# Attention set beside the end of stage one, a re-ordered join of stages three and four, and 64-row cosine tiles

### What does this kernel compute?

```python
# first layer, attention
qq = einsum('bnsd,ndq->bnsq', Q, Wc2q) + bc2q      # 8 features a head; kq likewise
dots = einsum('bnsq,bntq->bnst', qq, kq)
fid = dots / maximum(qn[..., :, None] * kn[..., None, :], EPS_COS)   # cosines
qw = fid * (1.0 + 0.1 * sin(fid * pi))
cw = einsum('bnsd,bntd->bnst', Q, K) / sqrt(HD)
probs = softmax(0.5 * qw + 0.5 * cw); heads = einsum('bnst,bntd->bnsd', probs, V)
...
# first layer, feed-forward (512-token chunks in the kernel)
out = einsum('bsh,dh->bsd', silu(x @ wg.T) * (x @ wu.T), wd)
...
# second layer, recurrence over the 1024 positions of a batch
dt = softplus(mixed @ dt_W + dt_b); bt = tanh(mixed @ b_W + b_b); ct = tanh(mixed @ c_W + c_b)
decay = exp(dt * a); state = decay * state + dt * bt * mixed
y = (ct * state + d_skip * mixed) * sigmoid(gate)
x2 = x + y @ out_W + out_b
```

### What does the change do?

- Attention: the cosine tiles hold eight of the nine products of planes (low with low is left out) in 64 rows, once in each half of the partitions, and each half serves one 512-key chunk. A head needs 12 loads for this instead of 6. No rows are cleared.
- The first pair's loads are issued beside the end of stage one, the tiles lie where stage one doesn't write, the flag is made inside the last step of stage one, and the meeting is dropped; only the first exponential phase waits for the last stores. V loads and output stores go to GpSimd's queue. The stage-three weights are loaded ahead of the last pair instead of the first.
- Join: most of the last chunk's feed-forward and its output normalization stand behind or among the steps of the first batch's recurrence; the meeting is dropped.

```diff
+            for c in range(2):
+                for rep, n in enumerate((3, 3, 2)):
+                    at = 64 * c + rep * 24
+                    sp.dma_start(fq[hh][at:at + n * NQ, :], ...
+                    sp.dma_start(fk[hh][at:at + n * NQ, :], ...
...
-                            last = pe.matmul(bank(2 * (u % 2) + c), fq[hh][:, st * P:(st + 1) * P],
-                                             fk[hh][:, c * 512:(c + 1) * 512], start=True, stop=True)
+                            last = pe.matmul(bank(2 * (u % 2) + c), fq[hh][64 * c:64 * c + 64, st * P:(st + 1) * P],
+                                             fk[hh][64 * c:64 * c + 64, :], start=True, stop=True)
...
+            for r in range(2):
+                sp.wait_ge(s_st[r], 96 * 2)
+            load_f(sp, 0, 0)
             step1_sp(B - 1, 0)
+            load_f(sp, 0, 1)
             step1_sp(B - 1, 1, ahead=False)
+            for hh in range(2):
+                load_c(sp, 0, hh)
...
-            meet(sp, 1)
...
-            for a in fq + fk:
-                pool.memset(a, 0.0).then_inc(rows_cleared, 1)
...
 (VectorE, the join)
+            def chain_dve():
+                scan_dve(0, 0)
+                states_dve(0, 0)
+                ffn_dve(B - 1, 1, 1, 3)
+                gate_dve(0, 0)
+
-            ffn_dve(B - 1, 1, 0, HT)
+            ffn_dve(B - 1, 1, 0, 1)
             conv_dve(0, 0)
+            first_dve(0, 1, before_last=chain_dve)
+            ffn_dve(B - 1, 1, 3, 5)
+            mix_dve(0, 0)
+            ffn_dve(B - 1, 1, 5, HT)
             out_dve(B - 1, 1)
-            scan_dve(0, 0)
-            first_dve(0, 1)
-            states_dve(0, 0)
-            gate_dve(0, 0)
-            mix_dve(0, 0)
-            meet(dve, 3)
...
 (TensorE, the join)
-            ffn_up(B - 1, 1, 0, 1)
             pe.wait_ge(w5_in, W5_IN)
             router_pe()
-            ffn_up(B - 1, 1, 1, 2)
+            pe.wait_ge(act_pre, now(5, 2 * B - 1, 5))
             pe.wait_ge(prep5_act, 1)
             turn_first_pe(0, 0)
-            ffn_up(B - 1, 1, 2, 3)
+            ffn_up(B - 1, 1, 0, 1)
             inner_pe(0, 0)
-            ffn_up(B - 1, 1, 3, HT)
-            ffn_down(B - 1, 1, 0, TPC)
             gates_pe(0, 0)
             scan_pe_1(0, 0)
             scan_pe_2(0, 0)
+            ffn_up(B - 1, 1, 1, 5)
             mix_pe(0, 0)
-            meet(pe, 3)
+            ffn_up(B - 1, 1, 5, HT)
+            ffn_down(B - 1, 1, 0, TPC)
```

More of the change, by code:

```diff
@@ L140, in build_program @@
         o = 2048
-        logits = take(UNITS * S).rearrange("p (u n) -> p u n", u=UNITS)
         fq = [take(S // 2).bitcast(BF16) for _ in range(2)]
-        fk = [take(S // 2).bitcast(BF16) for _ in range(2)]
+        fk = [take(S // 4).bitcast(BF16) for _ in range(2)]
         qs = [take(S).bitcast(BF16).rearrange("p (a n) -> p a n", a=2) for _ in range(2)]
@@ L147, in build_program @@
         sn = [take(S) for _ in range(2)]
+        assert o <= R3 - 8 * S
+        logits = take(UNITS * S).rearrange("p (u n) -> p u n", u=UNITS)
         pT = [take(ST * 4 * P).rearrange("p (t n) -> p t n", t=ST) for _ in range(2)]
@@ L156, in build_program @@
         share = take(S)
+        o += S // 2
         prefetched = o
@@ L333, in build_program @@
         act_a = sem("act_a")
+        act_c = sem("act_c")
         act_b = sem("act_b")
@@ L423, in load_f @@
             gh = 2 * g + hh
[L424 to L428, removed]
+            for c in range(2):
+                for rep, n in enumerate((3, 3, 2)):
+                    at = 64 * c + rep * 24
+                    sp.dma_start(fq[hh][at:at + n * NQ, :],
+                                 fq_planes[0:n, bass.ds(gh, 1), :, :].rearrange("l o d n -> l (o d) n")).then_inc(f_in[hh], 16)
+                    sp.dma_start(fk[hh][at:at + n * NQ, :],
+                                 fk_planes[rep, bass.ds(gh, 1), :, c * 512:(c + 1) * 512].rearrange("o d n -> (o d) n").partition_broadcast(n)).then_inc(f_in[hh], 16)
         def load_c(sp, g, hh):
@@ L510, in _, with pair_sp @@
                     load_norms(0, hh)
[L512 to L519, removed]
+            def pair_sp(g, last=False):
                 for hh in range(2):
@@ L536, in pair_sp @@
                         load_c(sp, g + 1, hh)
[L537 to L545, removed]
+            pair_sp(0)
+            with sp.Fori(1, PAIRS - 1) as g:
+                pair_sp(g)
             for dst, src in ((w1, rows(t["L0_attn_W1"])), (w2, rows(t["L0_attn_W2"])), (wm, rows(t["L0_attn_Wm"])),
@@ L554, in _ @@
                 sp.dma_start(wqoT[:, k, NQ:NQ + 1], t["L0_attn_bqo"][k * P:(k + 1) * P].unsqueeze(1)).then_inc(w3_in, 16)
-            pair_sp(0, first=True)
-            with sp.Fori(1, PAIRS - 1) as g:
-                pair_sp(g)
             pair_sp(PAIRS - 1, last=True)
-            store_att(PAIRS - 1)
-            sp.wait_ge(att_out, 16 * (PAIRS + 1))
-            meet(sp, 2)
+            sp.wait_ge(att_out, 16 * PAIRS)
+            meet(sp, 1)
             for dst, src in ((wo, rows(t["L0_attn_Wo"])), (bo_b, t["L0_attn_bo"].partition_broadcast(P)),
@@ L681, in _ @@
                                pattern=[[-1, P]], channel_multiplier=1).then_inc(s_const, 1)
-            meet(pool, 1)
-            for a in fq + fk:
-                pool.memset(a, 0.0).then_inc(rows_cleared, 1)
+            for r in range(2):
+                pool.wait_ge(s_st[r], 96 * (B + 1))
+                pool.wait_ge(vs_out[r], 64 * (B + 1))
             pool.memset(fold, 0.0).then_inc(fold_made, 1)
@@ L692, in _, with load_v, store_att @@
                                    pattern=[[-1, HD]], channel_multiplier=1).then_inc(fold_made, 1)
-            meet(pool, 2)
+            def load_v(g):
+                pool.dma_start(v_pair, v_pairs[bass.ds(g, 1)].rearrange("o (t p) d -> p (o t) d", p=P)).then_inc(v_in, 16)
+            def store_att(g):
+                pool.wait_ge(att_made, 2 + 2 * g + 2)
+                pool.dma_start(att_pairs[bass.ds(g, 1)].rearrange("o (t p) d -> p (o t) d", p=P), att_s).then_inc(att_out, 16)
+            load_v(0)
+            with pool.Fori(1, PAIRS) as g:
+                pool.wait_ge(pv_made, 4 + 4 * g)
+                load_v(g)
+                store_att(g - 1)
+            store_att(PAIRS - 1)
+            meet(pool, 1)
             pool.memset(ones, 1.0).then_inc(prep_c, 1)
@@ L761, in scan_pool_1 @@
                 n = 2 * i + r
-                pool.wait_ge(act_a, now(15, n, 9))
+                pool.wait_ge(act_a, now(13, n, 9))
                 pool.wait_ge(dve_a, now(15, n, 6))
@@ L774, in scan_pool_2 @@
                     pool.wait_ge(dve_a, now(15, n, 10 + k))
-                    pool.wait_ge(act_a, now(15, n, 14 + k))
+                    pool.wait_ge(act_c, now(2, n, 1 + k))
                     pool.tensor_tensor(ct[:, k], ct[:, k], state[:, k], ALU.mult).then_inc(pool_a, 1)
@@ L808, in _ @@
             pool.memset(xpad[:, :, S + 1:S + 2], 0.0).then_inc(prep5, 1)
-            for r in range(2):
[L810 to L815, removed]
+            ffn_pool(B - 1, 0)
+            pool.wait_ge(w5_in, W5_IN)
+            first_pool(0, 1)
+            scan_pool_1(0, 0)
+            scan_pool_2(0, 0)
+            ffn_pool(B - 1, 1)
+            pool.wait_ge(dve_out, now(5, 2 * B - 1, 5))
+            for r in range(2):
+                pool.wait_ge(x_out[r], 16 * (B + 1))
+            pool.wait_ge(zero_in, 16 * (E + 1))
             pool.iota(x_token.bitcast(I32), [[P, TILES]], base=0, channel_multiplier=1).then_inc(const6, 1)
@@ L985, in _ @@
             sines_act(0, prev=False)
+            for r in range(2):
+                act.wait_ge(s_st[r], 96 * (B + 1))
+                act.wait_ge(vs_out[r], 64 * (B + 1))
             exp_act(0, prev=False)
@@ L1067, in rates_act @@
                 act.wait_ge(prep5_act, 3)
-            act.sem_inc(act_a, 15)
+            act.sem_inc(act_a, 13)
+            act.sem_inc(act_c, 2)
             act.sem_inc(act_b, 6)
@@ L1111, in steps_act @@
                 act.activation(l, l, ACT.Exp).then_inc(act_a, 1)
-                act.wait_ge(act_a, now(15, n, 12))
+                act.wait_ge(act_a, now(13, n, 10))
                 act.activation(l, l, ACT.Ln, bias=1.0).then_inc(act_a, 1)
@@ L1134, in scaled_act @@
             def scaled_act(i, r):
+                if i == 0 and r == 0:
+                    for c in range(2):
+                        act.wait_ge(x_out[c], 16 * (B + 1))
                 act.wait_ge(pe_b, now(8, 2 * i + r, 1))
@@ L1180, in _ @@
             decay_act(0, 0)
-            meet(act, 3)
+            scan_act_2(0, 0)
+            ffn_act(B - 1, 1, 1, HT)
             for i in range(B // 2 - 1):
@@ L1282, in unit_dve, with flags_dve @@
                 dve.sem_inc(s_sq, 1)
+            def flags_dve():
+                flags = step(flag_made, [0])
+                dve.wait_ge(norms_made, 2 * 2 * B)
+                flags(dve.tensor_reduce(low_norm, fp(1024, 2 * B * H * ST), AX.X, ALU.min))
```

(54 more changed lines are left out.)

52 lines of the change are left out of this document (17 added, 35 removed).

### What did one profiled run look like?

The page is one execution under the profiler, slowest core; times in us unless marked ns, Lnnn a source line. Parts: engine busy times, 40 slices in busy tenths (PEclk is TensorE's granted clock), DMA queues, the critical chain, the costliest instruction groups (busy, mean ns, idle before and its releaser), DMA issues.

```text
span 2221.4 us, 29474 instructions
## 1 busy us (share of the span) xinstructions
PE 1825.9 (82%) x8694; PEld 1065.1 (48%) x8787; DVE 1415.4 (64%) x2541; ACT 1114.5 (50%) x1619; POOL 313.3 (14%) x224
## 2 busy tenths in 40 slices
PE   7974799999999999998589999893888785639883
PEld 5651345555555555554455556552454544425551
DVE  4875688888888888885357667734475646211113
ACT  3554799999999999996111111122414140111113
POOL 0000000000000000000112111103332635322232
PEclk9985999999999999999689999996999797859997
DMA  4653321112111111110700110100010201023345
GB/s 123 179 144 89 100 70 60 58 59 65 64 61 64 61 64 62 65 61 15 214 19 24 43 47 9 48 19 0 19 38 22 75 17 55 27 94 96 96 100 165
DMA packets 184124, 149.47 MB, mean 67 GB/s; under 512 B 89415, under 2 KB 155839, under 8 KB 184068
## 3 DMA queue, kind: packets, MB, share of 16 engines
q1 hardware_dynamic: 175716, 140.15, 20.5%
q0 software_dynamic: 7680, 8.56, 2.0%
q10 hardware_dynamic: 672, 0.07, 0.0%
HBM read 94.44 MB, written 54.44 MB: 67 GB/s over the span
## 4 chain that ended last, share of the span: by engine, by line
PE 42%; issue 21%; DVE 16%; ACT 10%; POOL 5%; SPq 4%; DMA 1%; DVEq 1%; ACTq 0%; POOLq 0%
PE banks L1913 8%; PE banks L2243 5%; PE banks L1858 5%; PE banks L2077 5%; DVE arena L1369 4%; PE banks L1871 4%; ACT arena L958 3%; PE banks L1893 3%; DVE arena L1385 3%; PE banks L2249 2%; DVE arena L1459 2%; ACT arena L937 1%; PE banks L1882 1%; PE banks L2130 1%; POOL x_by_expert L748 1%
## 5 line engine op out<-in xcount | busy, mean ns | idle before, releaser
L1369 DVE SCALAR_TENSOR_TENSOR arena<-arena,banks 128x1024 f32<-128x1024 f32 x256 | 310.1, 1219 | 70.4 <-ACT arena L958 59.7
L1385 DVE CUSTOM_DVE_ANT_0 arena<-arena,banks 128x1024 f32<-128x1024 f32 x256 | 306.7, 1218 | 24.1 <-PE banks L1913 8.5
L972 ACT ACTIVATE arena<-arena 128x1024 f32<-128x1024 f32 x256 | 291.9, 1144 | 21.3 <-DVE arena L1385 19.6
L958 ACT ACTIVATE arena<-banks 128x1024 f32<-128x1024 f32 x256 | 261.5, 1028 | 51.0 <-PE banks L1893 37.6
L1858 PEld LDWEIGHTS banks<-arena 128*128 128x128 f32 x2048 | 231.7, 141 | 91.1 <-issue 64.3
L1858 PE MATMUL banks<-arena 128*128 128x128 f32 x2048 | 270.6, 275 | 3.5 <-ACT arena L937 1.3
L1913 PE MATMUL banks<-arena 128*128 128x512 bf16 x977 | 248.7, 383 | 27.6 <-DVE arena L1385 12.5
L2077 PE MATMUL banks<-arena 128*128 128x512 f32 x448 | 208.0, 625 | 24.1 <-ACT arena L1077 7.2
L937 ACT ACTIVATE arena<-banks 128x512 f32<-128x512 f32 x336 | 191.5, 599 | 12.5 <-PE banks L1858 12.5
L1893 PE MATMUL banks<-arena 128*128 128x512 bf16 x466 | 150.7, 399 | 49.8 <-DVE arena L1369 23.6
L2021 PE MATMUL banks<-arena 128*128 128x512 f32 x384 | 172.9, 600 | 3.4 <-ACT arena L1030 3.4
(11 more groups left out here) (226 smaller groups left out, 2521.0 us busy)
## 6 DMA issues: line engine op xcount, KB each, us to landing
arena<-in_L_attn_x SPq DMA_DIRECT2D x16, 512.0 KB, 4.8
arena<-q_planes SPq DMA_DIRECT2D x64, 128.0 KB
arena<-k_planes SPq DMA_DIRECT2D x64, 128.0 KB
q_planes<-arena SPq DMA_DIRECT2D x16, 384.0 KB, 3.1
k_planes<-arena SPq DMA_DIRECT2D x16, 384.0 KB, 4.3
arena<-q_planes SPq DMA_DIRECT2D x32, 192.0 KB
arena<-k_planes SPq DMA_DIRECT2D x32, 192.0 KB
arena<-fq_planes SPq DMA_DIRECT2D x96, 48.0 KB
```

Of the source, the lines that this page charges most:

```text
L958: act.activation(sn[u % 2], bank(2 * (u % 2), 2), ACT.Sin, scale=SIN_SCALE).then_inc(sin_made, 1)
L972: act.activation(logits[:, u, :], logits[:, u, :], ACT.Exp, scale=-1.0, bias=nmax[:, u:u + 1], accum_out=rsum[:, u:u + 1]).then_inc(exp_ma ...
L1369: dve.scalar_tensor_tensor(out=logits[:, u, :], in0=sn[u % 2], scalar=10.0, in1=bank(2 * (u % 2), 2), op0=ALU.add, op1=ALU.mult).then_inc( ...
L1385: dve.tensor_tensor_reduce(out=logits[:, u, :], in0=logits[:, u, :], in1=bank(2 * (u % 2), 2), scale=1.0, scalar=3.0e38, op0=ALU.add, op1= ...
```

### How long did it take before?

| what | us |
|---|---|
| median time of three runs | 2219.12 |
| time of the profiled execution | 2223.14 |
| its span | 2221.4 |
| TensorE busy | 1825.9 (82%) |
| VectorE busy | 1415.4 (64%) |
| ScalarE busy | 1114.5 (50%) |
| GpSimd busy | 313.3 (14%) |
| TensorE in the chain that ended last | 42% |

### What did the forecast say?

A different bound in each place: late loads at attention's start, nearly full VectorE and ScalarE in steady pairs, idle TensorE at the join. 13 + 14 + 12 = 39 us off 2219 gives 2180, 8 times in 10 between 2150 and 2207.

### Faster or slower?

Faster: a run takes 2.4% less time than it did.

The changed kernel takes 2168.41 us (median of four runs, 2163.81 to 2172.09) against 2218.43 us for the kernel before (four runs): a ratio of 0.9758, 95% interval 0.9736 to 0.9781. The medians differ by 50 us, the ratio stands for 54.

The account below looks back on a forecast made before the run.

Parts of the forecast that it names:

- Join: Join of stages three and four: the last chunk's feed-forward fills 30 us in which TensorE does nothing; 12 us saved.
- the output normalization would give much back: Join, on VectorE: the last chunk's output normalization now stands ahead of stage four's second half, leaving a gain of 12 us.
- Start of attention: End of stage one: early loads, no meeting or clearing; first cosine matmul at about 169 instead of 183, 13 us saved.
- Steady pairs: Attention pairs of 51 us: TensorE saves up to 3 us, the total 0.9 a pair, about 14 us in 16 pairs.
- takes a matmul off the chain: Steady pairs: two 64-row matmuls in different row halves may run side by side, shortening the chain cosine, sine, product.
- The way to slower: SyncE issues 12 more loads a pair, 8.7 us; half on the path in 15 pairs costs 65 us, giving 2245 us.

### Why was the prediction right, and where it was not?

The prediction was 2180 us, 39 us less than before, and the kernel took 2168.41, 50 us less. Direction and range held. The gain has no single large cause; it is the sum of four parts of 10 to 16 us, and the prediction had three of them. That the time still fell into the stated range is owed to a range wide enough to hold a term that the sum left out.

- **The part that was missing, and the main reason for the larger gain: the place of the stage-three weight loads.** The diff moves them from ahead of the first pair to ahead of the last, and the sum had no term for that. In the kernel before, SyncE issued them until 237 us, the second pair's cosine loads came behind them, and ScalarE waited 8.8 us at the start of that pair and 2.9 us once more; the second sine phase took 39.6 us where later ones take 27.4. With the weight loads alone put back, the ratio to the kernel before rose from 0.9758 to 0.9831, 16 us. A late start alone doesn't bring the wait about: with the start put back and the weight loads in their new place the second sine phase took 26.4 us. With 12 loads a head instead of 6 the old place costs more than it did before (97.6 us against 90.2 from the first exponential to the third sine phase), so some of the 16 us is a price that the 64-row tiles would have brought; of the kernel before's time the trace puts 12 us (39.6 - 27.4) on the old place.
- **Join, forecast 12 us.** The mechanism was right: the last chunk's feed-forward fills the 30 us in which TensorE had nothing to do. The size was somewhat too small. The new join alone on the kernel before gave 0.9927, 16 us; the old join alone put back in the changed kernel cost 11 us. The prediction said that the output normalization would give much back, because it stands ahead of stage four on VectorE, and the trace shows it there: the stretch up to stage four is 20 us shorter, and then TensorE waits 8.2 us for the first normalization of stage four, which VectorE could start only 4.4 us after it had finished the output normalization. In that gap VectorE waited for constants that GpSimd makes when the output has been stored. The prediction did not have what followed: the granted clock falls from its level of 2.4 GHz towards that of 1.2 (0.67 in the mean of one window), and the next batch takes 106 us at 0.88, where the kernel before took 100 at 0.95. The page TensorE: Matmul & The Clock Gate of the Trainium skill, part 1, describes a gate that sets the clock by how busy the engine has been. The traces agree, with 0.50 in windows of before that hold no matmul. The dropped meeting had no share: with it put back the kernel took 2164.5 us, ratio 0.9731.
- **Start of attention, forecast 13 us.** The first cosine matmul was forecast at 169 and came at 168.6 instead of 183.25; the first exponential phase is 13.3 us ahead. With a meeting and the first pair's loads put back behind stage one, the kernel lost 10 us by the ratios, and its trace (of the slowest of four runs) is about 20 us late. The term agrees with this, but these runs don't measure it closely.
- **Steady pairs, forecast 0.9 us a pair, 14 us in all.** The traces show 0.76 us a pair; with the old 128-row tiles alone put back the kernel lost 10 us. The prediction took a pair for 51 us, which is a quarter of the window that it had read and not a period: by the table loads of ScalarE it is 51.8 us in the kernel before. The sum doesn't use that number. The reading that VectorE and ScalarE were nearly full and could follow by little was right: they are busy for 181 and 193 of 204 us in the kernel before. That both matmuls run side by side was right too: the couple of matmuls of one unit takes 0.39 us instead of 0.59. But the step "takes a matmul off the chain" was incomplete: entering and leaving the 64-row tiles costs TensorE 0.2 to 0.25 us beside transposes, which eats the 0.21 us saved there. With 64 rows and both matmuls on the same rows the kernel lost 28 us.
- **The way to slower, SyncE's 12 more loads a pair, didn't come about.** They are issued half a pair ahead at 0.77 us each, and in steady pairs no engine is seen to wait for them. It would have shown at the second pair, had the weight loads stayed: there ScalarE waited 9.4 us, and the stretch up to the third sine phase took 7 us more than in the kernel before. (12 loads at 0.72 us are 8.6 us a pair, not 8.7; the 65 us of that forecast stand.)

The four parts, each undone alone, cost 16 + 11 + 10 + 10 = 47 us of the 54 that the ratio stands for; with 6 us of uncertainty on each they agree with the whole. Two of them, the weights and the start, were undone with 12 loads a head, so they hold a price that the kernel before didn't pay. And they rest on the ratios: the kernel before was itself 9 us slower in the session of these four runs, and by the plain medians the parts add up to 68 us, more than the 50 measured. Two things stay open: how the join's part lies between 11 and 16 us, and how much of the lower clock behind the new join is due to the wait of 8.2 us. The traces speak for the wait. A wait of 6.6 to 8.2 us stood right ahead of the batch in all six traces with the new join and without a meeting behind it, at 0.87 or 0.88; with the meeting put back there was none, and the batch took 97 us at 0.93; and the trace with the old join put back, at 0.89, has a wait of 4.1 us at the start of the batch where the kernel before has 2.6. But no run removed that wait and changed nothing else.

### What carries over to other kernels?

When a diff moves loads in the program order of a queue that issues in order, price what stands behind them in the queue, at the first place where it is needed: here 0.7 to 0.8 us for each cosine load and 26.5 us for the 25 weight loads together, which cost 16 us although their own data was not needed for another 800. When small matmuls are packed into row halves, count the changes of tile shape around them before counting the time saved, and put them beside work that needs a change anyhow. When an idle stretch of TensorE is filled, look for the next place where it waits: here a gap of 8 us followed, and the batch behind it took 6 us more at a lower clock. Then follow the gap back: of the 20 us from the end of the output normalization to the end of the normalization that TensorE waited for, VectorE spent 4.4 waiting for constants of GpSimd, and some 7.7 because its last step ran beside GpSimd (10.3 us for eight tiles; eight such tiles at 1557 us, with GpSimd idle, took 2.7).

### What did the runs show of the hardware?

Eight products in 64 rows on one row half are slower than nine in 128 rows: 0.9886 of the kernel before against 0.9803, 18 us, though each single matmul took the same 0.38 us. The 15 pairs from the first to the sixteenth exponential phase took 791.6 us against 774.6.

VectorE's last normalization step takes 0.40 us for a 128x256 tile, but where it runs beside a two-input operation of GpSimd it ends only with that operation (the changed kernel):

```profile
1500.59 4.50 POOL L783 TENSOR_TENSOR arena<-arena 128x2048 f32<-128x2048 f32 x1
1500.72 4.52 DVE L1475 TENSOR_SCALAR arena<-arena 128x256 f32<-128x256 f32 x1 [1.81 <-POOL arena L753]
```

Of the 160 such steps in that trace, 22 take 1.9 to 4.5 us, and each of these runs beside a two-input operation on GpSimd and ends 0.15 us behind the end of one; the 130 steps with GpSimd idle take 0.42 us at most.

And loads of 128 KB for the first exponential phase, issued in a row by SyncE, took up to 2.8 us each to issue, and the last of them 13.5 us to land, in the chain of waits of after:

```profile
187.80 2.83 SPq L442
...
193.67 13.53 DMA arena<-k_planes
```
